# Causal attention with a quantised product: row sums of the softmax by a fold on VectorE, and a third of some additions moved to GpSimd

**Profiler page.** One profiled execution on the slowest core, in us unless ns is written; L12 is line 12 of the kernel. 1 busy time (PEld: TensorE's weight loads), 2 busy tenths in 40 slices (PEclk: granted clock), 3 DMA queues, 4 the chain that ended last, 5 costly groups with the idle time before them and its releaser, 6 DMA issues.

```text
span 870.6 us, 13166 instructions
## 1 busy us (share of the span) xinstructions
PE 844.7 (97%) x3993; PEld 510.2 (59%) x3993; DVE 708.9 (81%) x1696; ACT 386.5 (44%) x566; POOL 498.6 (57%) x474
## 2 busy tenths in 40 slices
PE   4898999999999999999999999999999999999996
PEld 3555555566556555566656665665655655556556
DVE  6876989777887889778887789868887799878786
ACT  4543443445444444444444444344444444435752
POOL 5755547654567456665466555665456654674661
PEclk9999999999999999999999999999999999999997
DMA  3213351233303341152302334053211534010000
GB/s 88 49 26 75 74 152 32 70 86 74 73 14 92 84 118 50 31 124 63 74 23 64 85 80 116 13 118 74 61 37 32 117 74 122 14 48 27 3 22 26
DMA packets 40279, 56.71 MB, mean 65 GB/s; under 512 B 6928, under 2 KB 17168, under 8 KB 39696
## 3 DMA queue, kind: packets, MB, share of 16 engines
q1 hardware_dynamic: 40208, 55.86, 26.4%
HBM read 4.33 MB, written 1.05 MB: 6 GB/s over the span
## 4 chain that ended last, share of the span: by engine, by line
PE 91%; DVE 3%; POOL 3%; issue 1%; ACT 1%; DMA 0%; POOLq 0%; DVEq 0%; ACTq 0%
PE o_ps L800 28%; PE max L763 17%; PE st L779 14%; PE st L782 14%; PE misc L719 3%; PE misc L696 3%; POOL acc L1377 2%; PE misc L649 2%; PE misc L650 2%; PE misc L651 2%; PE misc L662 1%; PE misc L664 1%; PE misc L663 1%; DVE part_max L1079 1%; PE max L731 1%
## 5 line engine op out<-in xcount | busy, mean ns | idle before, releaser
L1377 POOL TENSOR_TENSOR acc<-acc,probs 128x512 f32<-128x512 f32 (+5 forms) x256 | 340.0, 1328 | 197.6 <-ACT probs L936 183.1
L936 ACT ACTIVATE probs<-st 128x1024 f32<-128x1024 f32 (+1 forms) x320 | 281.3, 896 | 369.5 <-PE st L782 366.0
L1079 DVE TENSOR_REDUCE part_max<-max 128x1 f32<-128x512 f32 x384 | 253.9, 682 | 49.2 <-PE max L763 46.6
L800 PE MATMUL o_ps<-probs,v 128*64 128x512 f32 (+3 forms) x1280 | 270.8, 542 | 1.3 <-POOL probs L1350 1.0
L1110 DVE TENSOR_TENSOR acc<-acc,probs 128x512 f32<-128x512 f32 (+2 forms) x190 | 164.8, 867 | 2.2 <-POOL probs L1350 1.6
L800 PEld LDWEIGHTS o_ps<-probs,v 128*64 128x64 f32 x1280 | 76.7, 136 | 128.0 <-issue 87.4
L1373 POOL TENSOR_TENSOR acc<-probs 128x512 f32<-128x512 f32 (+2 forms) x32 | 54.1, 1690 | 89.1 <-ACT probs L936 89.1
L1350 POOL TENSOR_SCALAR_AFFINE_SELECT probs<-probs 128x256 f32<-128x256 f32 x128 | 61.0, 477 | 51.6 <-ACT probs L936 51.3
L1084 DVE TENSOR_REDUCE part_max<-max 128x1 f32<-128x256 f32 (+1 forms) x188 | 76.6, 408 | 9.5 <-PE max L763 9.0
L1085 DVE CUSTOM_DVE_ANT_0 junk<-max,mask_qk 128x128 f32<-128x128 f32 x252 | 70.2, 279 | 4.4 <-PE max L763 4.3
L1004 DVE TENSOR_TENSOR stage<-misc,stage 128x512 fp32r<-128x512 f32 x56 | 38.6, 690 | 41.8 <-ACT stage L889 40.9
(11 more groups left out here) (207 smaller groups left out, 1280.2 us busy)
## 6 DMA issues: line engine op xcount, KB each, us to landing
kx_1a<-stage SPq DMA_DIRECT2D x32, 128.0 KB, 2.3
kx_1b<-stage SPq DMA_DIRECT2D x32, 128.0 KB, 2.3
qx_1a<-stage SPq DMA_DIRECT2D x32, 128.0 KB, 2.3
qx_1b<-stage SPq DMA_DIRECT2D x32, 128.0 KB, 2.3
v<-xn SPq DMA_DIRECT2D x4, 1024.0 KB, 4.7
kx_0a<-stage SPq DMA_DIRECT2D x24, 128.0 KB, 2.3
kx_0b<-stage SPq DMA_DIRECT2D x24, 128.0 KB, 2.3
qx_0a<-stage SPq DMA_DIRECT2D x24, 128.0 KB, 2.3
```

The source lines that it names most:

```text
L800: mm = pe.matmul(o_ps[HEAD * h:HEAD * (h + 1), c0:BLOCK], v_sb[pair.parity][:, j, HEAD * h:HEAD * (h + 1)], probs[u % RING][:, h, c0:BLOCK ...
L936: act.activation(probs[u % RING][:, :, c0:BLOCK], st_ps[u % 2][:, :, c0:BLOCK], ACT.Exp, scale=SCALE).then_inc(probs_done, 1)
L1079: dve.tensor_reduce(part_max[:, b, row, ch:ch + 1], logits[:, :], AX.X, ALU.max).then_inc(max_taken, 1)
L1377: pool.tensor_tensor(to[:, :, c0:BLOCK], to[:, :, c0:BLOCK], probs[u % RING][:, heads, c0:BLOCK], ALU.add).then_inc(acc_pool, 1)
```

**Old kernel.**

- time, median of 3 runs: 871.39 us (870.33 to 871.67)
- the profiled execution: 872.33 us, its span 870.6 us
- TensorE (PE) busy: 844.7 us, 97%
- its weight loads (PEld): 510.2 us, 59%
- VectorE (DVE) busy: 708.9 us, 81%
- ScalarE (ACT) busy: 386.5 us, 44%
- GpSimd (POOL) busy: 498.6 us, 57%
- chain that ended last: PE 91%, DVE 3%, POOL 3%, issue 1%, ACT 1%

**Reference program.**

```python
def _L0_attn_ref(x, Wq, Wk, Wv, Wo, bo):       # x is (1, 2048, 128), 16 heads of 64
    q = (x @ Wq)...; k = (x @ Wk)...; v = (x @ Wv)...     # each to (N, HEADS, S, HEAD_DIM)
    logits = jnp.einsum('nhid,nhjd->nhij', q, k) * scale
    logits = logits + causal[None, None, :, :]
    attn = jax.nn.softmax(logits, axis=-1)
    out = jnp.einsum('nhij,nhjd->nhid', attn, v)
    return out @ Wo + bo
...
    x_int = jnp.clip(jnp.round(x / scale), -QB, QB)       # _L0_ffn_ref
    x_dq = jnp.nan_to_num(x_int * scale, nan=0.0, posinf=10000.0, neginf=-10000.0)
    w = ternary_weight.astype(jnp.float32) - 1.0
    return jnp.einsum('bsi,oi->bso', x_dq, w) + bias
...
x = x + _L0_attn_ref(_layernorm(x, axis=-1), ...)
x = x + _L0_ffn_ref(_layernorm(x, axis=-1), ...)
```

**Change tried.**

- The sum over the partitions is no longer a product of ones with 512 columns. VectorE transposes acc in squares of 32x32 and adds up each square's rows, for one head at a time, 3 and 2 steps ahead of the event (fold); TensorE then multiplies the 128x16 result with same_row, a matrix that adds the four groups of 32 partitions that hold the same row and copies the sum to 64 rows. The transpose after the product is gone.
- In blocks 2 and 3, in units whose number divides by 3 and that don't touch the diagonal, GpSimd adds both heads, and VectorE adds nothing. VectorE's next addition waits for it.
- The events' tables are laid out anew, with one of its own for the last pair.
- In the last pair the rounded rows are limited to one tile rather than two, and turned by one pass of transposes instead of two accumulating products; for the last block the lower limit is applied on the way out of PSUM, by VectorE and not ScalarE. The two units that end it are no longer added for both heads by GpSimd.

```diff
 SPLIT = 31
 SHARED = {2, 3}
+POOL_EVERY = 3
 SMALLEST_N = 256
 MASKED = -1e30
 LOWEST = -3e38
...
 
 
 EVENTS = {
-    1: ("v", 0, 6), 2: ("sum", -1, 3), 4: ("out", -1, 3), 5: ("k", 1, 0), 6: ("sum", 0, 0), 8: ("shift", 0, 2),
-    9: ("k", 1, 1), 10: ("v", 0, 7), 11: ("q", 1, 0), 12: ("out", 0, 0), 13: ("q", 1, 1), 14: ("sum", 0, 1),
-    16: ("v", 1, 0), 17: ("k", 1, 2), 18: ("out", 0, 1), 19: ("shift", 0, 3), 20: ("v", 1, 1), 21: ("q", 1, 2),
-    22: ("v", 1, 2), 24: ("v", 1, 3), 25: ("k", 1, 3), 26: ("sum", 0, 2), 28: ("v", 1, 4),
-    29: ("q", 1, 3), 30: ("out", 0, 2), 31: ("shift", 1, 0), 32: ("shift", 1, 1), 33: ("v", 1, 5),
+    1: ("v", 0, 6), 3: ("sum", -1, 3), 5: ("out", -1, 3), 6: ("shift", 0, 2), 7: ("sum", 0, 0), 9: ("k", 1, 0),
+    10: ("v", 0, 7), 11: ("q", 1, 0), 12: ("out", 0, 0), 13: ("k", 1, 1), 15: ("q", 1, 1), 16: ("v", 1, 0),
+    17: ("k", 1, 2), 19: ("shift", 0, 3), 20: ("v", 1, 1), 21: ("q", 1, 2), 22: ("sum", 0, 1), 24: ("v", 1, 2),
+    25: ("k", 1, 3), 26: ("out", 0, 1), 28: ("v", 1, 3), 29: ("q", 1, 3), 30: ("v", 1, 4), 31: ("shift", 1, 0),
+    32: ("shift", 1, 1), 33: ("v", 1, 5), 36: ("sum", 0, 2), 38: ("out", 0, 2),
+}
+
+
+FINAL_EVENTS = {
+    1: ("v", 0, 6), 3: ("sum", -1, 3), 5: ("out", -1, 3), 6: ("shift", 0, 2), 7: ("sum", 0, 0), 10: ("v", 0, 7),
+    12: ("out", 0, 0), 14: ("sum", 0, 1), 18: ("out", 0, 1), 19: ("shift", 0, 3), 26: ("sum", 0, 2), 30: ("out", 0, 2),
 }
...
     50: ("prod", 0, 3),
 }
 
-LAST_BY_VECTOR = PER_BLOCK * BLOCKS - 3
-
-
 LAST_ROOTS = {18: (0,), 26: (1,), 34: (2,), 45: (3,)}
 LAST_WORK = {
     16: ("measure", 0), 19: ("invert", 0), 21: ("measure", 1), 22: ("round", 0), 24: ("clip", 0), 27: ("invert", 1),
-    29: ("round", 1), 31: ("measure", 2), 32: ("clip", 1), 35: ("invert", 2), 38: ("round", 2), 39: ("clip", 2),
-    43: ("measure", 3), 46: ("invert", 3), 47: ("round", 3), 48: ("clip", 3),
+    29: ("round", 1), 31: ("measure", 2), 32: ("clip", 1), 35: ("invert", 2), 38: ("round and limit", 2), 41: ("join", 2),
+    43: ("measure", 3), 44: ("bias", 2), 46: ("invert", 3), 47: ("round", 3), 48: ("clip", 3),
+    50: ("bias", 3),
 }
 LAST_HELP = {
     20: ("normalise", 0), 28: ("normalise", 1), 37: ("normalise", 2), 41: ("root set", 3), 46: ("normalise", 3),
...
 
 def events_at(pair, s):
     now, u = at_step(pair, s)
-    table = FIRST_EVENTS if now.is_first else EVENTS
+    table = FIRST_EVENTS if now.is_first else FINAL_EVENTS if now.is_last else EVENTS
     if u in table:
         kind, rel, arg = table[u]
...
         rec = sb("rec", [P, BLOCK // 32])
-        recip = sb("recip", [P, BLOCK])
+        turned = sb("turned", [P, BLOCK])
         yT = sb("yT", [P, SEQ])
         ident = sb("ident", [P, P])
         mask_qk = sb("mask_qk", [P, P])
         ones = sb("ones", [P, HEAD])
+
+        same_row = sb("same_row", [P, HEAD])
+        folded = sb("folded", [P, 2, BLOCK // 32])
         stats = sb("stats", [P, TILES, 6])
         mean_var = sb("mean_var", [P, TILES, 2])
         root = sb("root", [P, TILES])
...
 
-        unclipped, above_even, below_even, quantT = (
+        unclipped, above, quant_even, quantT = (
             v_sb[0].rearrange("p t c -> p (t c)")[:, BLOCK * n:BLOCK * (n + 1)] for n in range(4))
-        above = [above_even, w_raw.rearrange("p n c -> p (n c)")]
-        below = [below_even, yT[:, 0:BLOCK]]
+        quant = [quant_even, w_raw.rearrange("p n c -> p (n c)")]
 
         ACC_POOL = [PER_BLOCK * (b + 1) - 1 for b in range(BLOCKS)]
         ACC_POOL0 = [sum(ACC_POOL[:b]) for b in range(BLOCKS)]
 
             return b in SHARED or (pair.is_last and b == BLOCKS - 1)
 
+        def by_vector(pair, b, j):
+
+            return is_shared(pair, b) and 0 < j and (j % POOL_EVERY != 0 or j >= PER_BLOCK * b)
+
         def shared_count(pair, b, n):
 
-            blocks = [c for c in sorted(SHARED) if c < b]
-            return pair.count(sum(ACC_POOL[c] for c in SHARED), sum(ACC_POOL[c] for c in blocks) + n)
+            def adds(of, c, upto):
+                return sum(by_vector(of, c, j) for j in range(upto + 1))
+
+            return sum(adds(Pair(i), c, ACC_POOL[c]) for i in range(pair.index) for c in SHARED) + sum(
+                adds(pair, c, ACC_POOL[c]) for c in SHARED if c < b) + adds(pair, b, n) or None
 
         def acc_ready(eng, pair, b):
...
 
-        def ends_all(pair, u):
+        def ends_late(pair, u):
 
             b, j = UNIT[u]
-            return pair.is_last and b == BLOCKS - 1 and j > LAST_BY_VECTOR
+            return pair.is_last and b == BLOCKS - 1 and j > PER_BLOCK * BLOCKS - 3
 
         def acc_ready_to(eng, pair, j):
 
-            wait(eng, acc_shared, shared_count(pair, BLOCKS - 1, min(j, LAST_BY_VECTOR)))
+            wait(eng, acc_shared, shared_count(pair, BLOCKS - 1, j))
             wait(eng, acc_pool, pair.count(ACC_POOL_PAIR, ACC_POOL0[BLOCKS - 1] + j))
+
+        def folds_at(now, u):
+
+            found = []
+            for s in (u + 1, u + 2, u + 3):
+                for kind, of, b in events_at(now, s):
+                    if kind == "sum":
+                        ended = UNIT0[b] + PER_BLOCK * (b + 1) + UNITS * (of.index - now.index)
+                        found += [(of, b, h) for h, at in ((A, max(s - 3, ended)), (B, max(s - 2, ended))) if at == u]
+            return found
 
         def wait_probs(eng, pair, u):
...
                     pe.transpose(misc[0:2 * PER_BLOCK, 0:P], row_max[arg % 2][:, :], ident[:, :]
                                  ).then_inc(filled["shift"], 1)
                 elif kind == "sum":
-                    acc_ready(pe, pair, arg)
-                    pe.matmul(misc[0:HEAD, :], ones[:, :], acc[arg % 2][:, A, :], start=True, stop=True)
-                    pe.matmul(misc[HEAD:P, :], ones[:, :], acc[arg % 2][:, B, :], start=True, stop=True
-                              ).then_inc(filled["sum"], 1)
+                    wait(pe, fold_done, pair.count(2 * BLOCKS, 2 * (arg + 1)))
+                    for h in (A, B):
+                        mm = pe.matmul(misc[HEAD * h:HEAD * (h + 1), 0:BLOCK // 32], same_row[:, :], folded[:, h, :],
+                                       start=True, stop=True)
+                    mm.then_inc(filled["sum"], 1)
                 elif kind == "out" and pair.is_last:
 
                     pe.wait_ge(drained["out"], BLOCKS * (PAIRS - 2) + arg + 1)
                         mm = pe.transpose(misc[:, at], yT[:, BLOCK * arg:BLOCK * (arg + 1)][:, at], ident[:, :])
                     mm.then_inc(filled["xturn"], 1)
                 elif kind == "qturn":
-                    pe.wait_ge(quant_done, 2 * arg + 1)
+                    pe.wait_ge(quant_done, arg + 1)
                     for to, at in last_banks(kind, arg):
                         for c in range(at.start, at.stop, P):
-                            pe.matmul(to[:, c:c + P], above[arg % 2][:, c:c + P], ident[:, :], start=(c == at.start),
-                                      stop=False, skip_group_check=True)
-                    pe.wait_ge(quant_done, 2 * arg + 2)
-                    for to, at in last_banks(kind, arg):
-                        for c in range(at.start, at.stop, P):
-                            mm = pe.matmul(to[:, c:c + P], below[arg % 2][:, c:c + P], ident[:, :], start=False,
-                                           stop=True, skip_group_check=True)
+                            mm = pe.transpose(to[:, c:c + P], quant[arg % 2][:, c:c + P], ident[:, :])
                         mm.then_inc(filled[kind], 1)
                 elif kind == "prod":
                     pe.wait_ge(twt_done, 1)
...
                     wait(act, filled["shift"], pair.count(BLOCKS, arg + 1))
                     act.mul(shift[arg % 2][:, :], misc[0:2 * PER_BLOCK, 0:P], -1.0).then_inc(drained["shift"], 1)
-                elif kind == "qturn":
+                elif kind == "qturn" and arg < BLOCKS - 1:
+                    act.wait_ge(filled["qturn"], arg + 1)
                     wait(act, filled["prod"], arg or None)
-                    for n, (to, at) in enumerate(last_banks(kind, arg)):
-                        act.wait_ge(filled["qturn"], arg + n + 1)
-                        act.copy(quantT[:, at], to[:, at]).then_inc(drained["qturn"], 1)
+                    act.copy(quantT[:, :], last_bank(kind, arg)[:, :]).then_inc(drained["qturn"], 1)
 
             def take_root(ts, n):
 
                         if n < 3:
                             link(ins)
                     ins.then_inc(drained["out"], 1)
+                elif kind == "qturn" and arg == BLOCKS - 1:
+                    wait(dve, filled["prod"], arg or None)
+                    for n, (bank_of, at) in enumerate(last_banks(kind, arg)):
+                        dve.wait_ge(filled["qturn"], arg + n + 1)
+                        dve.tensor_scalar(quantT[:, at], bank_of[:, at], bottom[:, :], None, ALU.max
+                                          ).then_inc(drained["qturn"], 1)
```

(89 more changed lines are left out.)

**Effect.** Run time went up by 2.1%.

The changed kernel took 889.88 us (889.61 to 890.12), against 871.02 us before: a ratio of 1.0207, 95% interval 1.0189 to 1.0225. It became slower, by 18 us by the ratio and 18.9 between these two medians; whether the loss is over 2% the interval leaves open. Ratios are of fast runs alone: in the series of the first four experiments one run of the kernel before took 2070 us and is left out.

The account below looks back on a forecast made before the run. TensorE was taken to bound the middle of the kernel. Shorter sum products (14 us) and the last pair (6 less 1) save 19 us, new waits cost 4: 871.4 - 19 + 4 = 856 us, range 847 to 867.

Parts of the forecast that it names:

- TensorE sets the time, and what leaves its queue is worth its time: Middle of the kernel: TensorE busy nine tenths or more in most slices, so work removed saves its time if VectorE keeps up.
- The size of that gain: Row sums on TensorE: a pair of products falls from 0.84 to 0.4 us, 31 times, saving 14 us.
- Moving the events costs nothing: Events' places in TensorE's queue: the prediction gave no term for moving them.
- The folds' price on VectorE, 4 us of waits: Folds on VectorE: 8 us more a pair, load 86 to 88%, 4 us of new TensorE waits taken off the gain.
- GpSimd's double additions have room, and relieve VectorE: Additions of acc: GpSimd at 57% has room for five double ones a pair; VectorE loses five additions, 5 us a pair.
- The last pair's shorter turning gives 5 us: Last pair's rounded rows: dropping the second pass gives some 6 us, of which VectorE's longer rounding chain takes 1.
- The strongest way to the other side: Folds delay maxima in nearly all 62 steps, VectorE-GpSimd handovers as often: costs 25 us, gives 877 us; slower 0.09.

Follow-up runs that it names:

- the first four experiments: Against the changed kernel: folds cut to 32 columns, 865.12 us; no GpSimd double additions, 905.87; division ahead of the fold, 887.63; folds alone undone, 885.95.

**Why the prediction was wrong.**

The prediction was 856 us, a gain of 15; measured were 889.88, a loss of 18 (ratio 1.0207). The main cause has two parts. The folds' work on VectorE costs 24.4 us, more than the 20.7 that the shorter product saves; and the new places of the events, which the folds need, cost 14.6 us by themselves. The prediction put the first at 4 us and had no term for the second. Step by step, with the runs told by what they changed:

- **TensorE sets the time, and what leaves its queue is worth its time: right as far as it goes.** In the middle pairs before the change no wait of TensorE is listed, and unit for unit the short product is 0.77 to 0.79 us cheaper than the long one (in one odd unit of a middle pair 2.13 us with the long, 1.36 with the short).
- **The size of that gain: too small.** It was put at 0.84 - 0.4 = 0.44 us, 31 times, 14 us, with the 0.4 estimated from four records of one-column products that together took 0.58 us at a low clock. Measured at the same place, the long pair adds 1.21 us behind the scores of an odd unit and the short one 0.43; behind the values of an even unit it is 0.85 and 0.07. So the saving is 0.78 us, or 24 us for 31 sums. This miss was to the good side.
- **Moving the events costs nothing: a step that failed, by 14.6 us.** The new table of events was part of the change and had no term in the sum, and no reason was given for that. With the folds undone and everything else as changed the kernel still took 885.95 us, 1.65% above before, with VectorE at 75% only. With the events put back as well it took 872.18 us, ratio 0.9997, and its six middle pairs 604.2 us against 604.0. So the new places by themselves cost 14.6 us: of the 2.8 us more in a middle pair, 0.7 are two sum products that moved from behind the values of an even unit to behind the scores of an odd one (1.21 us instead of 0.85 each), 0.9 are two output products at dearer places (one 1.23 instead of 0.59, one 1.16 instead of 0.86), and 1.07 are one unit without any event, at a block's end, in which TensorE waits for maxima because VectorE does a division that used to stand elsewhere. The folds need these places all the same: with the folds kept and the events put back the kernel took 910.40 us, 20.5 more than with both.
- **The folds' price on VectorE, 4 us of waits: the largest miss, by 20 us.** It was argued from the mean load, put at 86 to 88% of the span. The load came out at 81%, as VectorE's additions became shorter, and yet the waits came. With all waits and products kept and only the folds cut to 32 columns (62 us of VectorE's work less) the kernel took 865.12 us; the whole folds' time thus costs 24.4 us, against the 24 that the short product gives. In the middle pairs the folds still gain: 615.7 us with them, 619.4 without. In the last pair with the end they lose 6.9 us (119.9 against 113.0), and cut to 32 columns they take 7.7 off it (112.2). There VectorE also measures, rounds and limits the rows, and the waits of TensorE that only the kernel with folds has in the last pair are 1.6 us for limited rows, 1.3 for a division and 1.1 for maxima. The changed kernel's timeline of VectorE around the first block's rounding:

```profile
830.04 0.71 DVE L1082 STREAM_TRANSPOSE turned<-acc 128x512 f32<-128x512 f32 x1 [0.40 <-POOL acc L1428]
830.79 0.69 DVE L1085 TENSOR_REDUCE folded<-turned 128x16 f32<-128x512 f32 x1
831.61 0.71 DVE L1082 STREAM_TRANSPOSE turned<-acc 128x512 f32<-128x512 f32 x1
832.36 0.69 DVE L1085 TENSOR_REDUCE folded<-turned 128x16 f32<-128x512 f32 x1
832.96 0.68 DVE L1229 TENSOR_SCALAR v<-xn,columns 128x512 f32<-128x512 f32 x1
833.68 1.39 DVE L1230 TENSOR_SCALAR v<-v,columns 128x512 f32<-128x512 f32 x1
835.10 0.69 DVE L1237 SCALAR_TENSOR_TENSOR v<-v 128x512 f32<-128x512 f32 x1
835.83 0.49 DVE L1241 TENSOR_SCALAR v<-v,columns 128x512 f32<-128x512 f32 x1
...
836.46 0.63 PE L758 MATMUL max<-ident,v 128*128 128x128 f32 x4 [1.56 <-DVE v L1241]
```

  Two folds stand ahead of four steps of limiting, and TensorE's transposes wait for the last.
- **GpSimd's double additions have room, and relieve VectorE: right.** Without them the changed kernel took 905.87 us, 16 more. With the long product and the old places they neither cost nor gave anything: the middle pairs took 604.2 us, 604.0 before.
- **The last pair's shorter turning gives 5 us: not borne out.** In the kernel without folds and with the old places it is the only part left beside the double additions, and the time was that of before within 0.2%. The turning itself did shrink, by more than was forecast: for the first block's rows, at full clock, from 1.95 us (two passes) to 0.60. But TensorE's wait for the last block's rounded rows grew from 2.4 us to 3.9 in that kernel, and to 5.8 in the changed one, where the sum had 1 us for VectorE's longer chain (and some 6 us for the turning, where its own rows, with a half or a third left, give 4.4 to 5.8); the wait for the probabilities of GpSimd in the last pair grew from 1.0 us to 2.6. This is read from the traces; no run had the old last pair beside the rest of the change.
- **The strongest way to the other side** (the folds hold up the maxima and GpSimd's handovers as often, 25 us in all and 877 us) came near the folds' price, 24.4 us. That is luck in part: it gave the 25 us to both causes, the handovers cost nothing that could be measured beside the long product, and the places weren't in it.

Added up in shares of 871 us, in the order in which the parts were put in: double additions and last pair about 0, new places +14.6, short product with folds of 32 columns -20.7, the rest of VectorE's time in the folds +24.4, together +18.3, the measured 18. The shares depend on this order: with the whole folds put in first they are +38 and the places then -20.5. Whether a fold with less of VectorE's work would win at the old places wasn't tried.

**What to carry to other kernels.**

A table of places is a change like any other: where two engines run a tight cadence and an event's place sets what stands beside it, give each moved event a term, by comparing the units it leaves and the units it enters, odd against even. A mean load of 81% is no room for a burst: price work on the second engine by the steps into which it falls (here 1.4 us into steps of 2.7 us in which VectorE had 0.5 us to spare on average), and if its size can be cut without touching the waits, cut it: the difference is the price of the work apart from all else. When a change has several parts, undo only the named part, and you see whether the name or its company costs the time; here the company cost 14.6 us and the named part 4. Then put the parts back in the other order too: where one needs the other, as the folds need their places, the price of each depends on the order, and only the sum is fixed.

**What the runs showed of the hardware.**

- VectorE's additions of acc (two inputs from SBUF) took 953 ns on average in 160 to 760 us before the change and 735 ns after it, for the same 128x512, with 108 and 76 of them; single ones took from 0.67 to 1.75 us before. Of the 108, the 22 that ran beside no addition of GpSimd's took 675 to 687 ns, and the other 86 took 1022 ns on average. The folds' transposes of acc, with one input, stayed within 669 to 716 ns, though 29 of 46 ran beside such an addition. In that stretch 32 additions less took 102.9 - 55.8 = 47.1 us off VectorE, 1.5 us for each, as the others became shorter too. The Trainium skill, GPSIMD Engine Reference, Specifications, says that GpSimd shares its SBUF interfaces with VectorE and contends with VectorE's instructions that have two SBUF inputs; the traces agree, with 1022 ns beside GpSimd's additions and 0.68 us apart from them, against the transposes' even 0.7 us.
- In the changed kernel's last pair TensorE was busy for 12.04 of 14.3 us, with a wait of 1.3 us at their end. In the next 9.3 us the granted clock was 0.83 on average, that is, a part of them at 1.2 GHz, and products took 0.63 us that take 0.39 at 2.4. The columns are window, length, busy us of PE, PEld, DVE, ACT and POOL, granted clock, DMA share and GB/s; the timeline is below:

```profile
768.40:782.70 14.30, 12.04 (x61) 7.05 (x61) 12.49 (x30) 4.80 (x8) 6.71 (x9) 0.99 0.16 37
782.70:792.00 9.30, 9.30 (x37) 4.91 (x37) 5.51 (x15) 4.17 (x6) 5.83 (x3) 0.83 0.06 16
...
782.25 1.89 PE L746 MATMUL misc<-o_norm,wo 128*128 128x512 f32 x2 [1.31 <-DVE o_norm L1102]
...
784.37 0.63 PE L803 MATMUL st<-qy_1a,ky_1a 128*128 128x512 f32 x1
...
789.15 0.39 PE L800 MATMUL st<-qx_1b,kx_1b 128*128 128x512 f32 x1
```

  With the division put ahead of the fold that wait was gone, TensorE was busy for 13.1 of the same 14.2 us, the clock stayed at 1.00 in the 9 us behind, and the kernel took 2 us less.
